# Ten of sixteen units as three rounded products in the last projection of three pairs of chunks

### What is the reference?

```python
# 4096 tokens of 128 channels (4 x 1024 x 128), 64 experts of 32 hidden values
router_scores = softmax(xt @ Wr + br)
fs = grouped_routing_scores(router_scores)       # zero but for the chosen groups, then normalised
up   = einsum('td,edh->teh', xt, Wup) + bup
gate = einsum('td,edh->teh', xt, Wgate) + bgate
h    = silu(up) * gate * fs[:, :, None]
out  = einsum('teh,ehd->td', h, Wdown) + fs @ bdown   # float32
x    = x + gb * out
```

### What was edited?

Units 4 and 12 of pairs 1, 2 and 3 (q = 20, 28, 36, 44, 52, 60) join the odd ones in `SPLIT`, so units 3, 4, 5 and 11, 12, 13 of those pairs are split units in a row. The rounded weights get two more tiles; ScalarE and GpSimd make them in one more instruction each (after the first split unit's rounding, and ahead of the third `hid_lo`).

```diff
-SPLIT = tuple(q for q in range(3, UNITS) if q % 2 == 1)
+EXTRA = (4, 12)
+SPLIT = tuple(q for q in range(3, UNITS) if q % 2 == 1 or q % KT in EXTRA and q > KT)
...
-        wdown_hi = put(s, "wdown_hi", [P, KT // 2, D], F32R)
-        wdown_lo = put(s, "wdown_lo", [P, KT // 2, D], F32R)
+        wdown_hi = put(s, "wdown_hi", [P, KT // 2 + 2, D], F32R)
+        wdown_lo = put(s, "wdown_lo", [P, KT // 2 + 2, D], F32R)
...
+        extra_down = wdown_sb[:, EXTRA[0]:KT:EXTRA[1] - EXTRA[0], :]
+        def split_at(k):
+            return k // 2 if k % 2 else KT // 2 + EXTRA.index(k)
...
             for j, q in enumerate(SPLIT):                       # GpSimd
                 pool.wait_ge(high_made, j + 1)
                 if j >= 2:
                     pool.wait_ge(down_mm, SPLIT[j - 2] + 1)
+                if j == 2:
+                    pool.wait_ge(wdown_high, 2)
+                    nc.gpsimd.tensor_tensor(wdown_lo[:, KT // 2:, :], extra_down, wdown_hi[:, KT // 2:, :].bitcast(F32),
+                                            ALU.subtract).then_inc(wdown_low, 1)
                 nc.gpsimd.tensor_tensor(hid_lo[:, j % 2], hid[:, q % RING], hid_hi[:, j % 2].bitcast(F32),
...
                 if q in SPLIT:                                  # ScalarE
                     round_high(SPLIT.index(q))
+                if q == SPLIT[0]:
+                    nc.scalar.activation(wdown_hi[:, KT // 2:, :], extra_down, ACT.Copy).then_inc(wdown_high, 1)
...
                         if j == 0:                              # TensorE
                             pe.wait_ge(wdown_low, 1)
+                        if k in EXTRA:
+                            pe.wait_ge(wdown_low, 2)
                         pe.wait_ge(low_made, j + 1)
...
-                            mm(into[s], wdown_hi[:, k // 2], hi, start=False, stop=False)
-                            mm(into[s], wdown_lo[:, k // 2], hi, start=False, stop=False)
-                            last = mm(into[s], wdown_hi[:, k // 2], lo, start=False, stop=(k == KT - 1))
+                            mm(into[s], wdown_hi[:, split_at(k)], hi, start=False, stop=False)
+                            mm(into[s], wdown_lo[:, split_at(k)], hi, start=False, stop=False)
+                            last = mm(into[s], wdown_hi[:, split_at(k)], lo, start=False, stop=(k == KT - 1))
```

More of the change, by code:

```diff
@@ L582, in _ @@
             pool.wait_ge(wdown_high, 1)
-            nc.gpsimd.tensor_tensor(wdown_lo[:, :, :], odd_down, wdown_hi[:, :, :].bitcast(F32),
+            nc.gpsimd.tensor_tensor(wdown_lo[:, 0:KT // 2, :], odd_down, wdown_hi[:, 0:KT // 2, :].bitcast(F32),
                                     ALU.subtract).then_inc(wdown_low, 1)
@@ L825, in round_high @@
                 nc.scalar.activation(hid_hi[:, j % 2], hid[:, SPLIT[j] % RING], ACT.Copy).then_inc(high_made, 1)
-            nc.scalar.activation(wdown_hi[:, :, :], odd_down, ACT.Copy).then_inc(wdown_high, 1)
+            nc.scalar.activation(wdown_hi[:, 0:KT // 2, :], odd_down, ACT.Copy).then_inc(wdown_high, 1)
             for c in range(2):
```

### What does the profiler show before the change?

One profiled execution on the slowest core, in us unless ns is written; L12 is line 12 of the kernel. 1 busy time (PEld: TensorE's weight loads), 2 busy tenths in 40 slices (PEclk: granted clock), 3 DMA queues, 4 the chain that ended last, 5 costly groups with the idle time before them and its releaser, 6 DMA issues.

```text
span 467.9 us, 5139 instructions
## 1 busy us (share of the span) xinstructions
PE 423.9 (91%) x1632; PEld 283.8 (61%) x1632; DVE 400.7 (86%) x781; ACT 261.8 (56%) x402; POOL 259.9 (56%) x123
## 2 busy tenths in 40 slices
PE   2889998999859999999999999989659999899995
PEld 2564457545747777777777777766525656565563
DVE  5996676499779999999999999997999779997782
ACT  4228743224877887788778877763535234442421
POOL 0000217500026898889888988883637764776652
PEclk9989997999969999999999999997959999999999
DMA  8723000000049444444445777300049987992003
GB/s 261 282 108 112 1 0 2 0 1 0 1 125 235 179 181 180 180 181 179 181 179 224 271 269 269 136 0 0 2 141 317 312 309 237 346 329 77 0 1 90
DMA packets 26221, 69.01 MB, mean 147 GB/s; under 512 B 2769, under 2 KB 11601, under 8 KB 25426
## 3 DMA queue, kind: packets, MB, share of 16 engines
q1 hardware_dynamic: 21696, 66.56, 39.9%
q10 hardware_dynamic: 4498, 2.12, 1.6%
HBM read 37.21 MB, written 29.36 MB: 142 GB/s over the span
## 4 chain that ended last, share of the span: by engine, by line
DVE 51%; PE 34%; issue 7%; ACT 4%; POOL 3%; DMA 1%; SPq 0%; DVEq 0%; ACTq 0%; POOLq 0%
PE keys_ps L1681 9%; DVE keys_ps L1152 6%; DVE keys L1156 5%; DVE keys_ps L1153 5%; DVE keys L1155 5%; PE keys_ps L1540 4%; POOL hid_lo L590 3%; PE keys_ps L1675 3%; DVE keys_ps L1134 3%; DVE keys L1135 2%; PE keys_ps L1676 2%; PE keys_ps L1677 2%; PE keys_ps L1410 2%; DVE hid L1322 2%; PE wide_ps L1516 2%
## 5 line engine op out<-in xcount | busy, mean ns | idle before, releaser
L574 POOL TENSOR_TENSOR held<-silu,gate 128x1024 f32<-128x1024 f32 x56 | 134.4, 2406 | 32.6 <-ACT gate L777 28.2
L590 POOL TENSOR_TENSOR hid_lo<-hid,hid_hi 128x1024 fp32r<-128x1024 f32 x31 | 73.7, 2382 | 42.4 <-ACT hid_hi L825 42.4
L774 ACT ACTIVATE silu<-wide_ps,cols_sb 128x1024 f32<-128x1024 f32 x64 | 71.6, 1119 | 35.1 <-PE wide_ps L1614 35.1
L777 ACT ACTIVATE gate<-wide_ps,cols_sb 128x1024 f32<-128x1024 f32 x64 | 71.6, 1118 | 18.5 <-PE wide_ps L1614 18.5
L825 ACT ACTIVATE hid_hi<-hid 128x1024 fp32r<-128x1024 f32 x31 | 32.8, 1058 | 71.9 <-DVE hid L1322 67.8
L1681 PE MATMUL keys_ps<-hid,wdown_sb 128*128 128x512 f32 x132 | 64.8, 617 | 7.5 <-DVE hid L1322 7.5
L1322 DVE TENSOR_TENSOR hid<-back,wide_ps 128x1024 f32<-128x1024 f32 x49 | 57.8, 1214 | 10.4 <-issue 9.8
L1612 PE MATMUL wide_ps<-h2hi,wup_hi 128*128 128x512 f32 x128 | 57.7, 451 | 2.2 <-ACT probt L735 2.2
L1612 PE MATMUL wide_ps<-h2hi,wgate_hi 128*128 128x512 f32 x128 | 52.0, 406 | 0.0
L1614 PE MATMUL wide_ps<-h2lo,wup_hi 128*128 128x512 f32 x128 | 51.6, 403 | 0.0
L1613 PE MATMUL wide_ps<-h2hi,wup_lo 128*128 128x512 f32 x128 | 51.6, 403 | 0.0
(11 more groups left out here) (257 smaller groups left out, 846.5 us busy)
## 6 DMA issues: line engine op xcount, KB each, us to landing
spill<-held SPq DMA_DIRECT2D x52, 512.0 KB, 2.7
back<-spill SPq DMA_DIRECT2D x52, 512.0 KB, 4.4
x_sb<-in_x SPq DMA_DIRECT2D x8, 256.0 KB, 5.4
tabi_sb<-in_tabi SPq DMA_DIRECT2D x1, 2048.0 KB, 11.6
gated<-probt SPq DMA_DIRECT2D x4, 512.0 KB, 7.5
out_y<-res ACTq DMA_DIRECT2D x16, 128.0 KB, 2.0
w_raw<-in_wup SPq DMA_DIRECT2D x1, 1024.0 KB, 4.8
w_raw<-in_wgate SPq DMA_DIRECT2D x1, 1024.0 KB, 7.1
```

Of the source, the lines that this page charges most:

```text
L574: nc.gpsimd.tensor_tensor(product_at(q).rearrange("p s c -> p (s c)"), silu[:, q % 2], gate[:, q % 2], ALU.mult).then_inc(pair_made, 1)
L590: nc.gpsimd.tensor_tensor(hid_lo[:, j % 2], hid[:, q % RING], hid_hi[:, j % 2].bitcast(F32), ALU.subtract).then_inc(low_made, 1)
L774: nc.scalar.activation(silu[:, q % 2], wide_ps[0][:, :], ACT.Silu, bias=cols_sb[:, V_UP + k:V_UP + k + 1]).then_inc(silu_ready, 1)
L777: nc.scalar.activation(gate[:, q % 2], wide_ps[1][:, :], ACT.Identity, bias=cols_sb[:, V_GATE + k:V_GATE + k + 1]).then_inc(gate_kept, 1)
```

### How long did it take before?

| | |
|---|---|
| median of the timed runs | 467.03 us |
| the profiled execution: its time, its span | 469.68 us, 467.9 us |
| PE busy | 423.9 us (91%) |
| DVE busy | 400.7 us (86%) |
| ACT busy | 261.8 us (56%) |
| POOL busy | 259.9 us (56%) |
| PE by tens of us, 350 to 460 | 9.91, 10.00, 10.00, 10.00, 8.30, 10.00, 10.00, 9.04, 10.00, 10.00, 9.13 |
| granted clock from 360 us to 460 us | 1.00 |

### What did the forecast say?

TensorE sets the last stage's pace, but split units in a row must wait for one of two buffers. Losses of 2 x 2.6 (pairs 2, 3) + 1.0 (pair 1) + 0.2 (pair 0) = 6.4 us give 473.4 us, range 471.0 to 475.2.

### What happened to the run time?

New time over old: 1.0237, so slower.

The changed kernel took 477.46 us (median of 4 runs, 475.58 to 480.31), the kernel before 466.79 us (4 runs, 465.85 to 467.41): a ratio of 1.0237, 95% interval 1.0186 to 1.0289, or 10.7 us slower. In 25 later runs the kernel before took 465.62 to 471.5 us, the shortest at a mean granted clock of 0.977 and the longest at 0.955, so a difference of 1 or 2 us between medians of four runs says little.

The account below looks back on a forecast made before the run.

Parts of the forecast that it names:

- the terms for the other two pairs: Last stage, pairs 2 and 3: each should lose about 2.6 us, from later starts of units 5 and 13.
- Six rounded products save 2.0 us of TensorE's time: Last stage, TensorE: a plain unit takes 1.72 us, a split one 1.39 us, so six more split units save 2.0 us.
- From TensorE's end of unit 3 to unit 5 are 3.6 us, so unit 5 starts 1.9 us later: Units 3 to 5: unit 5 waits for unit 3's end plus 3.6 us, starting at 414.4 instead of 412.48, net 1.9 us later.
- Unit 13 starts 0.75 us later: Unit 13: the same buffer rule gives 428.4 against 427.68, where it already waits 0.96 us: 0.75 us later.
- In pair 1 most of the wait ahead of unit 5 hides behind VectorE, 1.0 us in all: Pair 1: VectorE is late around unit 8, so most of unit 5's wait should be hidden; loss counted as 1.0 us.
- The clock stays at full: TensorE in the last stage: the prediction states no clock change and gives it no term or size.
- Pair 0 pays 0.2 us for the two more weight tiles: Pair 0: the two extra weight tiles may cost 0.2 us.
- The other side, 465.0 us, if the new waits fall into old ones: Units 5 and 13: waits no longer than those already there leave only the 2.0 us saving, 465.0 us; chance of faster 0.05.

### Why was the prediction right in direction and wrong in size?

The prediction was 473.4 us with a range of 471.0 to 475.2; measured were 477.46 us, against 466.79 before. "Slower" was right, and so was the main mechanism, the wait for one of two buffers. One step failed outright (that in the first of the three changed pairs the wait would be mostly hidden), one thing was left out (TensorE's clock), and the terms for the other two pairs were too small.

**Main cause.** A unit is one tile of 128 hidden values for one pair of chunks. A split unit (three rounded products in place of each float32 product) needs its rounded halves in SBUF, and these have two buffers, so ScalarE can round a unit only when TensorE has finished the split unit two before it. With units 3, 4, 5 all split, that way, rounding 1.06 us, subtraction 2.4 us and handovers, 3.6 us in all, is longer than the one split unit (1.39 us) that TensorE has left; the same holds for units 11, 12, 13. TensorE waited for the low half 10 times and 12.8 us in the last three pairs of chunks, which hold the change, and 3 times and 3.4 us before; these three pairs took 98.55 us in place of 87.95. With three buffers they took 90.41 us, and the kernel 470.51 us (477.46 with two; 469.24 for the kernel before in the same batch), while the third buffer gave the kernel before nothing (87.97 us). That makes the buffers 8.1 of the 10.6 us in the profiled executions; 1.5 us of this is the fall of TensorE's clock in the first of the three pairs, which went away when the wait was filled with idle matmuls as well, so the way through the buffers itself is 6.6 us.

**What stands behind it.** Three buffers leave 2.5 us. With the six units taken as products alone, and nothing new for ScalarE and GpSimd, the three pairs took 86.98 us, 0.97 us less than before; the new work on these two takes this back and 2.5 us more, 3.4 us in all. GpSimd's three subtractions then run without a gap from 434.38 us on, and TensorE still waits 0.62 us for the third. With half of the subtraction left out for units 4, 5, 12 and 13 as well, the last three pairs took 84.61 us and the kernel 466.04 us (469.24 for the kernel before in that batch). GpSimd is slow at this: it takes 2.38 us for a 128x1024 subtraction, VectorE 1.21 us for the 128x1024 multiplication that makes `hid`. The Trainium skill, GPSIMD Engine Reference, section Engine selection, calls GpSimd about two times slower than VectorE for two-input elementwise work; the trace agrees (2.38 against 1.21 us), though the two operations are not the same. No run moved the subtraction to another engine, and VectorE was busy for 84% of the span.

**Step by step.**

- *Six rounded products save 2.0 us of TensorE's time.* Right in work, but not in time: with the six units taken as products and their rounding left out, the last three pairs gained 0.97 us. Before unit 13 TensorE waits on a chain that begins with VectorE, and what unit 12 saved became a longer wait there (1.31 us in place of 0.96 in pair 2). The prediction had counted the saving of units 4 and 12 only inside its net terms, which was sound.
- *From TensorE's end of unit 3 to unit 5 are 3.6 us, so unit 5 starts 1.9 us later.* The way was right: in pair 3 unit 3's last matmul ended at 445.33 us and unit 5 started at 448.96, 3.63 us. The 1.9 us were undersized. They compare this start with 412.48 us, a row of the chain of waits, which begins where the matmul before it ended; but when nothing holds TensorE up, a matmul starts before the one ahead of it has ended (0.39 us long, 0.23 us apart), and unit 5 really began at 412.21 us, as the timeline of the kernel before has it:

```profile
412.21 0.50 PE L1675 MATMUL keys_ps<-hid_hi,wdown_hi 128*128 128x512 f32 x1
```

By this start the same sum gives 2.15 us, and units 0 to 5 lost 2.18 us in pair 3. In pair 2 they lost 2.57 us: there the subtraction for unit 5 took 2.75 us and the way 4.04 us.
- *Unit 13 starts 0.75 us later.* Undersized: 0.99 us in pair 2 and 1.08 us in pair 3. Here the prediction added the 3.6 us to 424.84 us, when unit 12 could start, and not to the end of unit 11, 424.60 + 0.40 = 425.00 us; from there the sum gives 0.9 us. The new waits of 0.66 us ahead of unit 12 and of 1.22 us ahead of unit 4 in pair 2, which the prediction did not have, lie inside the same ways to units 13 and 5 and do not add to them. Pairs 2 and 3 thus lost 3.54 and 3.29 us where 2.6 each were forecast.
- *In pair 1 most of the wait ahead of unit 5 hides behind VectorE, 1.0 us in all.* This step failed. VectorE is late around unit 8 there, but TensorE had no wait in that place before, so there was none for the new one to fall into. The windows of the kernel before have TensorE busy for 5.87 of 6 us there (window, length, busy times of TensorE's matmuls, its weight loads, VectorE, ScalarE and GpSimd, granted clock, DMA share, GB/s):

```profile
386.00:392.00 6.00, 5.87 (x29) 3.77 (x28) 5.72 (x8) 2.59 (x4) 2.73 (x2) 1.00 0.66 217
```

Pair 1 lost 3.77 us, and 2.23 us with the wait filled and the clock at full. In that run 2.2 us were lost by unit 6, as much as in pair 3, and nothing more at unit 13: the old wait of 1.57 us ahead of it was what hid something.
- *The clock stays at full.* Not said, but assumed, as it had been 1.00 from 360 us on in spite of a wait of 1.57 us. After a wait of 2.19 us it stood at 0.50, 1.2 GHz, between 384.5 and 386 us, and five matmuls came 0.43 us apart in place of 0.23. Another wait of 2.06 us in pair 3 had no fall behind it. How often it falls in the timed runs stays open: filling the wait left the median at 477.56 us.
- *Pair 0 pays 0.2 us for the two more weight tiles.* About right: from the stage's first matmul to pair 1 were 29.50 us before and 29.75 us after, with different clocks in the first microseconds.
- *The other side, 465.0 us, if the new waits fall into old ones.* They did not. Even with the rounding of the six units left out, only half of the 2.0 us came: 0.97 us in the three pairs, and 466.46 us for the kernel against 469.24 of the kernel before in its batch.

The three pairs were forecast to lose 6.2 us and lost 10.6. Of the 4.4 us between, 1.2 are the hiding in pair 1 that did not come, 1.5 the clock, and 1.6 the undersized terms of pairs 2 and 3. The loss also adds up from the waits: 9.4 us of added idle time; 7 more waits, each of which costs some 0.26 us more than its idle time, as the tail of the matmul before it (0.16 us) is not overlapped and the first one after it holds up the next for 0.31 to 0.34 us in place of 0.23; less 2.0 us of work; plus 1.5 us for the clock. That is 10.7 us.

### What carries over to other kernels?

When an operand is made by a chain of other engines, moving one more unit to it is priced by the longest run of such units in a row, not by their share: compare the chain (buffer free, first engine, second engine, handovers: 3.6 us here) with the work that is left between using a buffer and wanting it again (1.39 us here). One more buffer took away 8.1 of the 10.6 us; then check the slowest maker in a row, which here was next. An old wait hid a new one here only where it stood in the very same place. And take starts and ends from one view: a start after a wait can't be compared with the row of a matmul that overlaps the one before it.

### What did the runs show of the hardware?

GpSimd's subtraction of 128x1024 took 2.35 to 2.4 us, but up to 2.84 us where VectorE's scaling of `gated` (line 1296) got in ahead of it. The timeline of the kernel after, pair 2, for GpSimd's subtractions of units 3 and 4 and for VectorE:

```profile
408.82 5.18 POOL L601 TENSOR_TENSOR hid_lo<-hid,hid_hi 128x1024 fp32r<-128x1024 f32 x2 [1.72 <-ACT hid_hi L836]
...
410.69 1.05 DVE L1296 SCALAR_TENSOR_TENSOR gated<-gated,vth 128x512 f32<-128x512 f32 x1
```

Of the 5.18 us the first subtraction has 2.38 and the second, which began at 411.15 us, 2.84; in pair 3, where no scaling runs, the same two took 4.74 us. The scaling began while the first subtraction ran and ended 0.54 us after it, and the second was 0.46 us longer than the first. In the kernel before a scaling that began at 384.15 us took 2.75 us, and ended 0.55 us after the subtraction beside it, which took no longer than usual:

```profile
384.00 2.35 POOL L590 TENSOR_TENSOR hid_lo<-hid,hid_hi 128x1024 fp32r<-128x1024 f32 x1 [2.25 <-ACT hid_hi L825]
```

So the one that came second seems to have stood until the first was done: VectorE's scaling of 0.74 us became up to 2.75 us, and GpSimd's subtraction was longer only where it came second. In the kernel before no `hid_lo` subtraction from 369 us on took over 2.41 us; in the kernel after those in a row leave the scaling only the place between two of them. The Trainium skill, SBUF — State Buffer, section Who interferes with whom, says that a VectorE instruction with both inputs in SBUF contends with a GpSimd instruction that reads SBUF; the scaling reads `gated` twice, and by that the trace agrees. No run moved the scaling away, so this reading is argued from the rows and not shown by an experiment.

TensorE's clock fell to 1.2 GHz after a wait of 2.19 us and not after one of 2.06 us in the same execution; with idle matmuls in the first wait, which left 0.51 us of it, the clock stayed at 1.00. Each is one profiled execution.
